# Two cross attentions on eight cores: scores computed once, keys in partitions, in 32x32 tiles of the TensorE array

## The edit

The scores are computed once, with keys in partitions, from plain float32 operands. The work is six groups (QUADS): four of layer 1, two of layer 0. Each group fills one PSUM tile SC of four banks, with matmuls of 32 rows by 32 columns of the array. VectorE takes the maxima over the keys with a reduce that transposes 32x32 blocks, splits them into three bfloat16 parts, TensorE turns them, and 64 matmuls subtract them in SC; ScalarE takes the exponentials in two halves of 1024 columns. The mask enters as matmuls of three rows. The values' outputs are transposed by VectorE, divided and transposed back. The outputs of both layers accumulate in one bank X. Core of the diff ("..." marks what is left out):

```diff
-PARTS = 3
-MROWS = 32 * PARTS
-SROWS = 3 * QD
-FROWS = SROWS + PARTS * NKV
-UNITS0 = 4
-RING = 5
+PARTS = 3
+GROUPS = 4
+ROWS = PARTS * 2 * GROUPS
+QUADS = [("second", 0, 0), ("second", 0, 1), ("second", 1, 0), ("first", 0, 0), ("first", 1, 0), ("second", 1, 1)]
-SN = [ps("sn0"), ps("sn1")]
-ST = [ps("st0"), ps("st1")]
-PR = [ps("pr0"), ps("pr1")]
-PV = [ps("pv0"), ps("pv1")]
+SC = ps("sc", 4)
+V = ps("pv", 2)
+T = ps("turned")
+X = ps("extra")
...
-    def spread_qk1(j, m, high):
-        part, dst, done = ((q1l, q1h)[high], qs1, ld_q1) if m == 0 else ((k1l, k1h)[high], ks1, ld_k1)
-        if j and m == 0 and high:
-            sp.wait_ge(po_m1, 8)
-        sp.wait_ge(ac_qk1h if high else dv_qk1l, j * 2 + m + 1)
-        for n in range(2):
-            to = n if high == (m == 0) else 1 - n
-            sp.dma_start(dst[to * S:(to + 1) * S, n, :],
-                         part[n * S:(n + 1) * S, :].bitcast(F32)).then_inc(done, 16)
-    def stack_q0():
-        for part, made, first in ((q0h, ac_q0h, 0), (q0l, dv_q0l, 1)):
-            sp.wait_ge(made, 2)
-            for k in range(first, PARTS, 2):
-                for a in range(4):
-                    sp.dma_start(qs0[k * QD:(k + 1) * QD, a].bitcast(F32).rearrange("p b m -> p (b m)"),
-                                 part[a * QD:(a + 1) * QD].bitcast(F32).rearrange("p b r q -> p (b r q)")
-                                 ).then_inc(ld_q0, 16)
...
+    sp.wait_ge(ac_q1, 1)
+    sp.wait_ge(po_qm, 2)
+    for h in range(4):
+        for g in range(GROUPS):
+            rows = slice(QD * g + HD1 * h, QD * g + HD1 * (h + 1))
+            sp.dma_start(qm1[rows, 1, h], q1s[rows]).then_inc(ld_qm, 16)
+    sp.dma_start(wo_sb[:], wo).then_inc(ld_wo, 16)
...
-    def maxima1(j, c):
-        unit = SN1_UNITS[j] + c
-        if c == 0:
-            pe.wait_ge(ld_km, 16 * PAIRS)
-            pe.wait_ge(ld_fold, 16)
-        if c % 4 == 0:
-            pe.wait_ge(ac_qm1, j * 8 + c + 4)
-            pe.wait_ge(dv_km1, c + 4 if j == 0 else 10 + c // 2)
-            if j and c:
-                pe.wait_ge(po_km1, 1)
-            if j and c == 0:
-                pe.wait_ge(ac_km1, 2)
-        free_sn(unit)
-        for hp in range(2):
-            mm(SN[unit % 2][:, hp * 256:(hp + 1) * 256],
-               qm1h[:, c, 2 * hp:2 * hp + 2, :].rearrange("p h q -> p (h q)"),
-               kb1h[:, c].rearrange("p a t -> p (a t)"), start=(hp == 0), stop=False)
-        for hp in range(2):
-            last = mm(SN[unit % 2][:, hp * 256:(hp + 1) * 256], negc_sb[j],
-                      fold1_sb[:, 0, c].rearrange("p n h t -> p (n h t)"), start=False, stop=(hp == 1))
-        last.then_inc(pe_sn, 1)
...
-    def scores1(j, c):
-        unit = ST1_UNITS[j] + c
-        if c == 0:
-            pe.wait_ge(ac_mt, 4 * j + 2)
-            if j == 0:
-                pe.wait_ge(ac_v1, 4)
-        if c % 4 == 0:
-            pe.wait_ge(po_m1, j * 8 + c + 4)
-        free_st(unit)
-        bank = ST[unit % 2]
-        for n in range(2):
-            o = bank[:, n * 256:(n + 1) * 256]
-            kh = kb1h[:, c, 2 * n:2 * n + 2, :].rearrange("p h t -> p (h t)")
-            kx = kx1[:, c, 2 * n:2 * n + 2, :].rearrange("p h t -> p (h t)")
-            mm(o, kh, qm1h[:, c].rearrange("p h q -> p (h q)"), start=(n == 0), stop=False)
-            mm(o, kx, qx1[:, c, n].rearrange("p h q -> p (h q)"), start=False, stop=False)
-        for n in range(2):
-            for hp in range(2):
-                last = mm(bank[:, n * 256 + hp * P:n * 256 + (hp + 1) * P],
-                          fold1_sb[:, hp, c, n].rearrange("p h t -> p (h t)"),
-                          mT1[:, j, c // 4, :], start=False, stop=(n == 1 and hp == 1))
-        last.then_inc(pe_st, 1)
...
+    def project_q0(r, first, last):
+        to = X[:, (r % 2) * TOKENS:(r % 2 + 1) * TOKENS]
+        for k in range(first, last):
+            mm(to, wq_sb[:, k, r, :], xT_sb[:, k, :], start=(r % 2 == 0 and k == 0), stop=False)
+    def scores(q):
+        layer, j, cq = QUADS[q]
+        if q:
+            pe.wait_ge(ac_ex, 2 * q)
+        if layer == "second":
+            if j == 0:
+                pe.wait_ge(ac_k1, 1)
+                pe.wait_ge(dv_qm, cq + 1)
+            else:
+                pe.wait_ge(ac_k1, 2)
+                pe.wait_ge(ld_qm, 16 * 16)
+        else:
+            pe.wait_ge(ac_k0, 2)
+            pe.wait_ge(ac_q0, 2)
+        for khi in range(2):
+            for r in range(GROUPS):
+                rows = slice(r * QD, (r + 1) * QD)
+                for c in range(4):
+                    if layer == "second":
+                        keys = ((cq * 2 + khi) * 4 + c) * QD
+                        weights = k1[rows, j, keys:keys + QD]
+                        moving = qm1[rows, j].rearrange("p h (a x c q) -> p h a x c q", a=2, x=2, c=4)[
+                            :, :, cq, :, c]
+                    else:
+                        b, g = 2 * j + c // 2, c % 2
+                        keys = b * S + khi * QD
+                        weights = k0m[rows, g, keys:keys + QD]
+                        moving = q0[rows, b].rearrange("p r q -> p (r q)")
+                    last = mm(SC[c * QD:(c + 1) * QD, r * H + khi * HALF:r * H + (khi + 1) * HALF], weights,
+                              moving, start=(khi == 0), stop=(layer == "first" and khi == 1),
+                              skip_group_check=True)
+        if layer == "second":
+            pe.wait_ge(dv_flags, j + 1)
+            pe.wait_ge(ld_few, 16)
+            for khi in range(2):
+                for r in range(GROUPS):
+                    rows = slice(r * QD, r * QD + PARTS)
+                    for c in range(4):
+                        keys = (cq * 4 + c) * CH + khi * QD
+                        last = mm(SC[c * QD:(c + 1) * QD, r * H + khi * HALF:r * H + (khi + 1) * HALF],
+                                  flags[rows, j, keys:keys + QD],
+                                  neg_sb[rows].unsqueeze(1).to_broadcast([PARTS, 4, CH]), start=False,
+                                  stop=(khi == 1), skip_group_check=True)
+        last.then_inc(pe_st, 1)
+    def turn(q):
+        pe.wait_ge(dv_p2, 2 * (q + 1))
+        pe.wait_ge(ld_few, 16)
+        for v in range(2):
+            last = nc.tensor.transpose(T[:].bitcast(BF16)[:, v * P:(v + 1) * P],
+                                       dg[:, v].rearrange("p g k -> p (g k)"), ident_sb)
+        last.then_inc(pe_turn, 1)
+    def fold(q):
+        pe.wait_ge(dv_mT, q + 1)
+        for half in range(2):
+            for h in range(4):
+                for r in (2 * half, 2 * half + 1):
+                    rows = slice(r * QD, r * QD + ROWS)
+                    for c in range(4):
+                        to = bank(r)[c * QD:(c + 1) * QD].rearrange("p (k h q) -> p k h q", k=2, h=4)[:, :, h]
+                        ms = mT[rows, :, c * QD:(c + 1) * QD].unsqueeze(1).to_broadcast([ROWS, 2, 2, QD])
+                        last = mm(to, selF_sb[rows, h, :], ms, start=False, stop=(h == 3),
+                                  skip_group_check=True)
+            last.then_inc(pe_fold, 1)
+    def values(q):
+        layer, j, cq = QUADS[q]
+        if layer == "second":
+            pe.wait_ge(ac_v1, 2 * j + 2)
+        else:
+            pe.wait_ge(ld_v0, 16 * 8 * PAIRS)
+        for r in range(GROUPS):
+            if r % 2 == 0:
+                pe.wait_ge(ac_ex, 2 * q + r // 2 + 1)
+            p = pT[:, q % 2, r * H:(r + 1) * H]
+            if layer == "second":
+                n, hh = r // 2, r % 2
+                for khi in range(2):
+                    for chi in range(2):
+                        rows = slice(chi * 64, chi * 64 + 64)
+                        for h in range(4):
+                            blk = ((cq * 2 + khi) * 2 + n) * 8 + hh * 4 + h
+                            to = V[h * QD:(h + 1) * QD, chi * H:chi * H + HALF].rearrange(
+                                "p (n k o q) -> p n o k q", n=2, k=2, o=2)[:, n, hh]
+                            cols = slice(khi * HALF + h * CH, khi * HALF + (h + 1) * CH)
+                            last = mm(to, v1b[rows, j, blk, :], p[rows, cols], start=(khi == 0),
+                                      stop=(khi == 1))
+            else:
+                for khi in range(2):
+                    for b in range(2):
+                        rows = slice(b * 64, b * 64 + 64)
+                        last = mm(V[r * QD:(r + 1) * QD, b * H:b * H + HALF],
+                                  v0b[rows, j, khi, r].rearrange("p g d -> p (g d)"),
+                                  p[rows, khi * HALF:(khi + 1) * HALF], start=(khi == 0), stop=(khi == 1))
+        if layer == "first":
+            pe.wait_ge(ld_consts, 16)
+            for khi in range(2):
+                for r in range(GROUPS):
+                    p = pT[:, q % 2, r * H + khi * HALF:r * H + (khi + 1) * HALF]
```

(215 more changed lines are left out.)

1259 lines of the change are left out of this document (289 added, 970 removed).

## The computation

```python
# layer 0: H 512, 32 query heads of 16, 8 key heads, 64 queries x 64 keys per sequence, rank-16 additions
q = x @ Wq + 2 * (x @ Aq @ Bq);  k, v likewise from ctx
attn = softmax(q k^T / sqrt(16));  context = attn v
x = x + context @ Wo + 2 * (context @ Ao @ Bo)
# layer 1: per sequence C = 64 channels, T = 512 positions, 8 heads of 8, chunks of 64 positions
q, k, v = ctx^T @ W^T + b
scores = q k^T / sqrt(8) + where(mask > 0, 0, -1e9)
out = softmax(scores) v;  out = (out @ W_out^T + b_out)^T * mask + x
y = (out - mean(out)) * rsqrt(var(out) + 1e-5)
```

## Baseline

| | us |
|---|---|
| time, median of 3 runs (lowest, highest) | 90.94 (89.51, 92.45) |
| profiled execution, span of the slowest core (core 5) | 90.1 |
| spans of the eight cores | 86.5 to 90.1 |
| PE busy | 75.2 |
| PEld busy | 58.3 |
| DVE busy | 56.8 |
| ACT busy | 51.3 |
| POOL busy | 58.6 |

### Profiler output for the unedited kernel

The page is one execution under the profiler, slowest core; times in us unless marked ns, Lnnn a source line. Parts: engine busy times, 40 slices in busy tenths (PEclk is TensorE's granted clock), DMA queues, the critical chain, the costliest instruction groups (busy, mean ns, idle before and its releaser), DMA issues.

```text
span 90.1 us, 2133 instructions; the slowest of 8 cores (86.5 to 90.1 us)
## 1 busy us (share of the span) xinstructions
PE 75.2 (83%) x808; PEld 58.3 (65%) x808; DVE 56.8 (63%) x108; ACT 51.3 (57%) x115; POOL 58.6 (65%) x73
## 2 busy tenths in 40 slices
PE   5999289389919999999991799999999999999700
PEld 5955079256908993887770587648568887879600
DVE  0054608179791704997996237829999887796660
ACT  6007657971895807887882565648945565323420
POOL 7807200360389999999928999769999050758720
PEclk9999999999995699999999858999999999999996
DMA  1989999399998994885866600479000000000033
GB/s 25 209 208 245 291 331 333 106 199 290 238 319 210 283 233 105 213 200 120 208 146 143 165 4 0 85 224 213 16 0 0 7 0 7 0 0 0 0 116 116
DMA packets 7225, 12.64 MB, mean 140 GB/s; under 512 B 1046, under 2 KB 3734, under 8 KB 7082
## 3 DMA queue, kind: packets, MB, share of 16 engines
q1 hardware_dynamic: 7072, 12.38, 53.1%
q10 hardware_dynamic: 144, 0.13, 0.4%
HBM read 7.74 MB, written 0.80 MB: 95 GB/s over the span
## 4 chain that ended last, share of the span: by engine, by line
PE 31%; DMA 24%; SPq 14%; DVE 14%; ACT 5%; issue 5%; POOL 2%; POOLq 1%; DVEq 0%; ACTq 0%
SPq L402 9%; DMA wq_sb<-in_wq 8%; DMA fold_sb<-in_fold 8%; DMA qs<-qs 5%; PE sn L541 4%; PE sn L545 3%; PE st L593 3%; DMA xT_sb<-in_mask 3%; DVE o0h L1224 3%; PE pv L617 3%; PE pr L650 3%; SPq L386 3%; PE st L635 2%; DVE wo_sb L1262 2%; PE pr L652 2%
## 5 line engine op out<-in xcount | busy, mean ns | idle before, releaser
L886 ACT ACTIVATE wq_sb<-st 128x512 f32<-128x512 f32 x20 | 12.0, 598 | 10.9 <-PE st L597 6.0
L1203 DVE TENSOR_REDUCE m<-sn 128x8 f32<-128x512 f32 x16 | 10.6, 688 | 9.6 <-PE sn L545 9.5
L1018 POOL TENSOR_TENSOR qx<-qs,consts_sb 128x1024 fp32r<-128x1024 f32 x8 | 15.2, 1916 | 0.2 <-DMA qs<-q1l 0.2
L1018 POOL TENSOR_TENSOR kx<-ks,consts_sb 128x512 fp32r<-128x512 f32 (+1 forms) x12 | 12.3, 1046 | 0.0
L541 PE MATMUL sn<-kb1h,qm1h 128*128 128x256 f32 x32 | 8.6, 357 | 1.8 <-DMA fold_sb<-masked_rows 1.4
L593 PE MATMUL st<-qm1h,kb1h 128*128 128x256 f32 x32 | 9.8, 329 | 0.1
L594 PE MATMUL st<-qx,kx 128*128 128x256 f32 x32 | 8.2, 280 | 0.0
L541 PEld LDWEIGHTS sn<-kb1h,qm1h 128*128 128x128 f32 x32 | 5.8, 225 | 3.3 <-DMA fold_sb<-masked_rows 1.6
L593 PEld LDWEIGHTS st<-qm1h,kb1h 128*128 128x128 f32 x32 | 6.0, 188 | 2.8 <-issue 0.8
L545 PE MATMUL sn<-fold_sb,folds_sb 128*128 128x256 bf16 x32 | 7.5, 322 | 0.0
L1025 POOL TENSOR_TENSOR qx<-xT_sb,qx 128x1024 fp32r<-128x1024 f32 x1 | 2.4, 2364 | 7.6 <-ACT qx L844 7.6
(11 more groups left out here) (208 smaller groups left out, 203.9 us busy)
## 6 DMA issues: line engine op xcount, KB each, us to landing
wq_sb<-in_wq SPq DMA_DIRECT2D x2, 512.0 KB, 7.7
wo_sb<-in_wo SPq DMA_DIRECT2D x1, 1024.0 KB, 8.5
qs<-q0h SPq DMA_DIRECT2D x8, 128.0 KB, 2.4
cn_sb<-in_cn SPq DMA_DIRECT2D x2, 256.0 KB, 4.0
cT_sb<-in_cT SPq DMA_DIRECT2D x1, 512.0 KB, 7.1
wkv_sb<-in_wkv SPq DMA_DIRECT2D x1, 512.0 KB, 8.2
fold_sb<-in_fold SPq DMA_DIRECT2D x1, 512.0 KB, 6.8
xT_sb<-in_xT SPq DMA_DIRECT2D x1, 512.0 KB, 7.4
```

The source lines that it names most:

```text
L886: f(pT[unit % RING], ST[unit % 2][:], ACT.Exp, scale=scale).then_inc(ac_ex, 1)
L1018: g.tensor_tensor(dst, src.unsqueeze(2).to_broadcast(shape), sel.unsqueeze(1).unsqueeze(3).to_broadcast(shape), ALU.mult).then_inc(done, 1)
L1203: v.tensor_reduce(m1[:, c // 4, (c % 4) * 8:(c % 4) * 8 + 8], SN[unit % 2][:].rearrange("p (m t) -> p m t", t=CH), AX_X, ALU.max).then_inc ...
```

## Expected

The prediction took the old kernel as bound by a chain heavy in data movement, the new by six serial groups: 7.5 us to first scores, 58 groups, 7 plain matmuls, 9 tail, sum 81.5; lower clock made it 83 us, range 75 to 94.

## Measured

New time over old: 1.147, so slower.

The changed kernel took 103.73 us (median of 4 runs, 103.17 to 106.73), the kernel before 91.69 us (median of 4). The ratio is 1.147, 95% interval 1.127 to 1.167: slower by about 15%, where 83 us had been forecast. The forecast's range ended at 94 us.

A forecast was written before the change was run, and what follows sets the result against it.

The forecast's parts named there:

- 7.5 to the first scores: Start of the kernel, before the six groups: the first scores were forecast to start at about 7.5 us.
- 58 for the groups: Serial chain of six groups through one four-bank scores tile: 9.6 us a group, six times 58 us.
- 7 for plain matmuls between them: Projections and output matmuls, plain four-byte: what doesn't fit into the gaps adds about 7 us.
- 9 behind the last exponentials: Kernel's end: values, normalising, last outputs, join and store after the last exponentials take about 9 us.
- the copies, the fold loads and the split operands: Data movement and issuing before the change, 33% of the span, about 30 us; stacked copies, fold loads, high and low parts removed.
- 1.5 us for short stretches at a lower clock: TensorE, whole kernel: short stretches at a lower clock add some, taking the sum of 81.5 us to 83.
- its other side: Most of the kernel at 1.2 GHz, 2.7 us of each group and projections doubled: about 96 us; slower by over 2% 0.24.
- the sign: Trace of the kernel before: TensorE half idle for 2 us, then granted half its clock for the next 2.
- 3.8 us of VectorE work into each group: Each group's VectorE work: two transposing maxima, 2.6 us, and nine small operations in three dependent steps, 1.2 us.
- The strongest rival: Theory C of the experiments, not in the prediction: TensorE simply has too much plain work; no chance given.

## Afterwards

### Why the prediction was wrong

The change computes the scores of two attention layers once, in six groups that pass in turn through one PSUM tile of four banks, with matmuls of 32 by 32 and 64 by 32 tiles, in place of computing them twice in alternating banks. The forecast was 83 us; the kernel took 103.7, against 91.7 before (ratio 1.147, 1.127 to 1.167).

**Main cause.** TensorE's work fell by about 8 us at full clock (72.0 to 63.6 on the slowest cores: busy time times granted clock, added over the stretches). Two things ate that and more. First, the serial chain makes TensorE wait for VectorE and ScalarE, and around such waits its clock was granted at half, 1.2 GHz: 28 us of the span against 5 before, 19 of them with TensorE at work against 3 (medians of the cores). Second, TensorE stopped for up to 2.8 us at about every 256th of its instructions in the first 40 us, 5.3 us a core: stops for its own code, by their places and because they went when the instructions became few. With 22 useless matmuls put into the waits, the cores' median span fell from 98.8 to 92.8 us. With the small matmuls of the first three groups replaced by few wide ones of about the same busy time, it was 94.4. With both, it was 88.7, against 87.3 for the kernel before; the ratio of the times went from 1.147 to 1.017 (1.001 to 1.032). The fillers' work doesn't belong to the kernel and may itself delay it a little, so this bounds the two losses rather than weighs them to the last us.

That explains why the kernel is slower than before. Of the distance to the forecast it explains the larger part: the forecast's sum was 81.5 us for one core, made of 7.5 to the first scores, 58 for the groups, 7 for plain matmuls between them and 9 behind the last exponentials. Measured were 8.2, 61.5, 12.2 and 17.0, together 98.9 (medians of the cores). With both losses taken away they were still 8.2, 54.8, 10.5 and 14.9, 88.4 together.

Point by point:

- The forecast took the copies, the fold loads and the split operands off the path. Right. Before, DMAs and their issue were about a third of the chain that ended last; after, no DMA is on it, and ScalarE's and GpSimd's busy time fell from 51 and 59 us to 22 and 8.
- It priced a group at 9.6 us, six at 58. The parts were right: two reduces of 1.23 us (forecast 2.6 for both), two exponentials of 1.02 (2.0), the score and flag matmuls 1.8 (1.8) wherever the clock was full and no stop fell into them. From first score to last exponential the groups took 9.5, 12.4, 13.0, 8.9, 9.1 and 8.6 us. The second and third are long mainly because the code stops and half clock fall there: with the few wide matmuls, and the same projections ordered into them, they took 9.6 and 9.9.
- It added 7 us for what of the plain matmuls doesn't fit into the gaps. Too small. Between a group's last exponential and the next group's first score stood 1.2, 0.7, 4.1, 0.1 and 6.1 us, 12.2 in all. One block of output matmuls, eight records of 5.4 us in all (median), stands between the fifth group's fold and the last group's scores. With the query and output matmuls in bfloat16, 13.4 us less busy time gave back 8.6 us.
- It put 9 us behind the last exponentials. This is the term that was furthest off: 17.0 us. The sum counted the last values, their normalising, the last outputs, the join and the store. But in TensorE's order the low-rank and first output matmuls of the second pair stand ahead of those values, and they wait 3.3 us for VectorE to normalise the group before, 2.2 of them behind the exponentials; then 9.3 us of TensorE work, part of it at half clock, and 5.5 us of VectorE, GpSimd and store follow. With only the values moved ahead of that wait, the tail was 14.6 us; with the waits filled and the full clock, 14.8.
- It allowed 1.5 us for short stretches at a lower clock. Wrong by its size: TensorE worked for 19 us at half clock, up to half of which is lost, and the filled waits gave back 6 us of span. The forecast had named the mechanism as its other side, all groups at half clock, 96 us, and gave slower 0.24. That price was too low by its own terms: 2.7 us doubled in each of six groups and 7 us of projections doubled, added to 81.5, make about 105, not 96. The trace of before already had the sign: TensorE idle for about half of 2 us, then half the clock for the next 2. And the forecast put 3.8 us of VectorE work into each group, behind which TensorE has only what its order puts there. The Trainium skill, TensorE: Matmul & The Clock Gate, Part 1, says that the throttled clock is the default and activity lifts it. The trace agrees: the same 64 score records took 2.37 us at half clock behind a wait of 1.7 us, and 1.49 us with the wait filled.
- Not in the forecast at all: the code stops. The kernel before has 808 matmul records in the profile, the changed one 1,732.
- Also left out: the forecast's sum is that of one core's span. The time is about 2 us above the slowest core's, and that core was 2.8 us above the median.

The strongest rival, that TensorE simply has too much work, is not the cause of the loss: the work at full clock went down. It bounds what could be gained, for with both losses gone TensorE was busy, fillers included, for 78.1 of the slowest core's 90.3 us. Nor is the work on the maxima the cause by itself: with VectorE's part of it left out the kernel still took 96.6 us.

What stays open: how the loss divides between clock and code exactly, since a code stop is also idle time that can lower the clock, and wide matmuls may hold the clock up where small ones don't; why the crossings behind 40 us cost nothing; and whether an order of TensorE's program exists that closes the waits with the kernel's own matmuls. It wasn't tried.

### What to carry to other kernels

Price a serial chain twice, once with the engine's own work at full clock and once at the clock that its waits will leave it, and look in the old trace for what followed its idle stretches. Count instructions as well as columns: 16-way tiling takes away array time, but the code must still arrive, and in these traces a plain float32 matmul is two weight loads and two matmul records. Write out the program order behind the last dependent result: the first instruction that waits there holds up all behind it, whatever they need.

### What the runs showed of the hardware

- 32 matmuls of 32x32 tiles with 256 float32 columns (64 records) took 1.49 us at full clock, one record each 23 ns, where the mean record lasted 0.38 us: they overlap about 16 deep. The Trainium skill, TensorEngine Tiling (Array Packing), section Overview, gives 16 independent tiles in this mode; the trace agrees.
- The transposing maximum over 1024 float32 elements in PSUM took 1.23 us, less than twice a plain reduce of 512 (0.69).
- 22 added matmuls made the kernel shorter: 98.8 to 92.8 us on the median core, with 8 us at half clock for 28.
- TensorE stopped between two matmuls of one run of 64 with nothing to wait for, for 2.3 us, and as the stop began a 16 KB instruction packet started, which took about 1 us; with about half of TensorE's instructions in the first 40 us (about 820 for 1,600) such stops went, but for one of 0.8 us on one core.
